# Router logits in one 128-row product, epsilon on GpSimd, filler products ahead of the first turned norm, and new orders in a cross-attention and mixture-of-experts kernel

**Profiler page.** One profiled execution on the slowest core, in us unless ns is written; L12 is line 12 of the kernel. 1 busy time (PEld: TensorE's weight loads), 2 busy tenths in 40 slices (PEclk: granted clock), 3 DMA queues, 4 the chain that ended last, 5 costly groups with the idle time before them and its releaser, 6 DMA issues.

```text
span 81.5 us, 1420 instructions
## 1 busy us (share of the span) xinstructions
PE 74.4 (91%) x464; PEld 64.0 (79%) x464; DVE 57.2 (70%) x150; ACT 43.0 (53%) x87; POOL 22.7 (28%) x45
## 2 busy tenths in 40 slices
PE   4999999944999999699999999999999999999940
PEld 4877678724897788378887998998889899999930
DVE  0008989999977999993495799980750997596360
ACT  1446988993993335369464713476453315763000
POOL 6020598879999807800000000000000000000000
PEclk9999999999999999999999999999999999999999
DMA  1899999920000000004999940006999963000024
GB/s 22 222 279 228 332 412 392 394 119 4 8 0 0 4 0 0 0 0 90 194 190 260 194 109 0 0 0 138 195 190 258 204 183 127 0 0 12 0 96 161
DMA packets 6599, 10.22 MB, mean 125 GB/s; under 512 B 808, under 2 KB 3520, under 8 KB 6592
## 3 DMA queue, kind: packets, MB, share of 16 engines
q1 hardware_dynamic: 6304, 9.99, 45.7%
q10 hardware_dynamic: 288, 0.14, 0.7%
HBM read 4.89 MB, written 1.05 MB: 73 GB/s over the span
## 4 chain that ended last, share of the span: by engine, by line
PE 72%; DVE 22%; issue 2%; DVEq 0%
PE bank_up L509 19%; PE bank_dn L631 14%; PE bank_up L521 4%; PE bank_mix L631 3%; PE bank_pT L679 3%; PE bank_pT L631 3%; DVE res L808 3%; PE bank_dn L530 3%; PE bank_nT L631 3%; PE bank_g L631 3%; PE bank_nT L571 3%; PE bank_g L509 3%; DVE stat L816 2%; DVE ve L822 2%; PE bank_dn L558 2%; PE bank_mix L558 2%
## 5 line engine op out<-in xcount | busy, mean ns | idle before, releaser
L391 ACT ACTIVATE h_hi<-scaled 128x512 fp32r<-128x512 f32 x16 | 10.0, 630 | 12.8 <-DVE scaled L879 10.3
L383 ACT ACTIVATE act<-bank_up,cols_in 128x512 f32<-128x512 f32 x16 | 10.8, 683 | 7.4 <-PE bank_up L509 7.4
L879 DVE TENSOR_TENSOR scaled<-score_all,act 128x512 f32<-128x512 f32 x16 | 10.6, 686 | 4.6 <-ACT act L383 4.5
L886 DVE TENSOR_TENSOR h_lo<-scaled,h_hi 128x512 fp32r<-128x512 f32 x16 | 10.8, 689 | 3.7 <-ACT h_hi L391 3.5
L509 PE MATMUL bank_up<-nT_hi,wup_hi 128*128 128x512 f32 x32 | 12.8, 402 | 0.0
L509 PE MATMUL bank_up<-nT_lo,wup_hi 128*128 128x512 f32 x32 | 12.6, 394 | 0.0
L509 PE MATMUL bank_up<-nT_hi,wup_lo 128*128 128x512 f32 x32 | 12.6, 393 | 0.0
L631 PE MATMUL bank_dn<-wdn_hi,h_hi 128*128 128x256 f32 x32 | 8.1, 284 | 0.0
L631 PE MATMUL bank_dn<-wdn_lo,h_hi 128*128 128x256 f32 x32 | 8.0, 281 | 0.0
L509 PEld LDWEIGHTS bank_up<-nT_hi,wup_lo 128*128 128x128 f32 x32 | 6.0, 188 | 1.4
L509 PEld LDWEIGHTS bank_up<-nT_hi,wup_hi 128*128 128x128 f32 x32 | 6.0, 188 | 1.0
(11 more groups left out here) (128 smaller groups left out, 174.9 us busy)
## 6 DMA issues: line engine op xcount, KB each, us to landing
score_all<-score_t SPq DMA_DIRECT2D x16, 256.0 KB, 5.0
res<-in_x_tok SPq DMA_DIRECT2D x4, 256.0 KB, 5.8
xt_in<-in_x_t SPq DMA_DIRECT2D x4, 256.0 KB, 6.3
wup_in<-in_wup SPq DMA_DIRECT2D x2, 512.0 KB, 7.1
wdn_in<-in_wdn SPq DMA_DIRECT2D x2, 512.0 KB, 7.7
out<-res SPq DMA_DIRECT2D x2, 256.0 KB, 3.0
out<-res SPq DMA_DIRECT2D x4, 128.0 KB, 1.8
ctx_in<-in_ctx_t SPq DMA_DIRECT2D x3, 128.0 KB, 3.8
```

The lines of the kernel that those rows point to most:

```text
L383: nc.scalar.activation(act[:, i % HS], bank_up[i % 2][:, :], ACT.Silu, bias=bup[:, i % E:i % E + 1]).then_inc(act_ready, 1)
L391: nc.scalar.activation(h_hi[:, i % NB], scaled[:, i % NB], ACT.Copy).then_inc(h_hi_ready, 1)
L879: nc.vector.tensor_tensor(scaled[:, i % NB], score_all[:, h, e], act[:, i % HS], ALU.mult).then_inc(scaled_ready, 1)
L886: nc.vector.tensor_tensor(h_lo[:, i % NB], scaled[:, i % NB], h_hi[:, i % NB].bitcast(F32), ALU.subtract).then_inc(h_lo_ready, 1)
```

**Timings so far.**

| | before |
|---|---|
| time, median of 2 runs | 83.88 us (83.74 to 84.02) |
| the profiled execution's own time | 83.62 us |
| its span | 81.5 us |
| TensorE busy | 74.4 us (91%) |
| VectorE busy | 57.2 us (70%) |
| ScalarE busy | 43.0 us (53%) |
| GpSimd busy | 22.7 us (28%) |
| last product of the chain ends | 77.5 us |
| mean of one `scale` and one `h_low` on VectorE, 128x512 | 686 and 689 ns |
| HBM read, written | 4.89 MB, 1.05 MB |

**Reference program.**

```python
def _L0_xattn_ref(teacher_logits, teacher_features, Wq, bq, Wk, bk):
    query = jnp.einsum('bnc,dc->bnd', teacher_features, Wq) + bq
    key = jnp.einsum('bnc,dc->bnd', teacher_features, Wk) + bk
    energy = jnp.einsum('bnd,bmd->bnm', query, key)
    attention = jax.nn.softmax(energy, axis=-1)
    return jnp.einsum('bln,bmn->blm', teacher_logits, attention)

def _L0_ffn_ref(x, Wg1, Wg2, Wup, bup, Wdown, bdown):
    xt = x.reshape(T, Dd)                      # T = 1024, Dd = 256
    logits = jnp.tanh(xt @ Wg1.T) @ Wg2.T      # (T, 8)
    _, top_idx = jax.lax.top_k(logits, 2)
    top_logits = jnp.take_along_axis(logits, top_idx, axis=1)
    top_scores = jax.nn.softmax(top_logits.astype(jnp.float32), axis=1)
    scores = jnp.zeros_like(logits).at[rows, top_idx].set(top_scores)
    up = jnp.einsum('td,ehd->teh', xt, Wup) + bup      # 8 experts, 128 hidden each
    h = jax.nn.silu(up)
    down = jnp.einsum('teh,eoh->teo', h, Wdown) + bdown
    return jnp.einsum('te,teo->to', scores, down).reshape(Bd, Sd, Dd)

x = x + _L0_xattn_ref(_layernorm(x), ctx, Wq, bq, Wk, bk)
x = x + _L0_ffn_ref(_layernorm(x), Wg1, Wg2, Wup, bup, Wdown, bdown)
```

**Patch.** The tanh of the gate is written to four groups of partitions, one for each tile of 128 tokens, 32 partitions apart, into a zeroed 128x128 tile. The second gate weight stands four times in a zeroed 128x32 tile, at the same partitions, in its own columns, so that one product gives the logits of all four tiles of a half. Variance plus epsilon moves from VectorE to GpSimd, for both norms. Ten products of zeros stand ahead of the first turned norm. All copies of queries and keys but the keys of batches 2 and 3 are now on VectorE (before, only query 1 was), two scalings of probabilities of batch 1 and one of batch 3 go to ScalarE, one of batch 2 stays there, and the call lists of all four engines are in a new order.

```diff
--- before.py
+++ after.py
@@ -78,7 +78,7 @@
-        wg2_t = sb("wg2_t", [E, E])
+        wg2_t = sb("wg2_t", [P, TT * E])
@@ -108,7 +108,7 @@
-        gate_t = sb("gate_t", [E, HT])
+        gate_t = sb("gate_t", [P, P])
@@ -216,7 +216,9 @@
-                    sp.dma_start(wg2_t[:, :], wg2).then_inc(d_wg2, 16)
+                    sp.wait_ge(wg2_zero, 1)
+                    for t in range(TT):
+                        sp.dma_start(wg2_t[t * Q:t * Q + E, t * E:(t + 1) * E], wg2).then_inc(d_wg2, 16)
@@ -246,6 +248,8 @@
+            pool.memset(wg2_t[:, :], 0.0).then_inc(wg2_zero, 1)
+            pool.memset(gate_t[:, :], 0.0).then_inc(gate_zero, 1)
@@ -258,14 +262,18 @@
             def rstd_2(b):
                 t = tiles(b)
-                pool.wait_ge(var2_ready, b + 1)
+                pool.wait_ge(stat2_step, 2 * (b + 1) * BT)
+                pool.tensor_scalar(ve2[:, t], mv2[:, t, 1], 1.0, EPS, ALU.mult, ALU.add).then_inc(ve2_ready, 1)
+                pool.wait_ge(ve2_ready, b + 1)
                 pool.tensor_tensor(rstd2[:, t], ve2[:, t], minus_half[:, t], ALU.pow).then_inc(rstd2_ready, 1)
             def rstd_1(b):
                 t = tiles(b)
-                pool.wait_ge(var1_ready, b + 1)
+                pool.wait_ge(stat1_step, 2 * (b + 1) * BT)
+                pool.tensor_scalar(ve1[:, t], mv1[:, t, 1], 1.0, EPS, ALU.mult, ALU.add).then_inc(ve1_ready, 1)
                 pool.tensor_scalar(nm1[:, t], mv1[:, t, 0], -1.0, 0.0, ALU.mult, ALU.add).then_inc(nm1_ready, 1)
+                pool.wait_ge(ve1_ready, b + 1)
                 pool.tensor_tensor(rstd1[:, t], ve1[:, t], minus_half[:, t], ALU.pow).then_inc(rstd1_ready, 1)
                 pool.wait_ge(nm1_ready, b + 1)
                 pool.wait_ge(rstd1_ready, b + 1)
@@ -294,27 +302,27 @@
                     nc.gpsimd.tensor_scalar(res[:, i, :], res[:, i, :], 1.0, shift1[:, i:i + 1], ALU.mult, ALU.add).then_inc(centred[b], 1)
-            wg1_parts()
             rstd_1(0)
             centre(0)
             rstd_1(1)
             centre(1)
+            rstd_2(0)
+            wg1_parts()
+            rstd_2(1)
             rstd_1(2)
             centre(2)
             wup_low(0)
-            rstd_2(0)
+            wup_low(1)
             rstd_1(3)
-            wup_low(1)
-            rstd_2(1)
             centre(3)
+            rstd_2(2)
             wdn_low(0)
+            wup_low(2)
+            wup_low(3)
+            rstd_2(3)
             wdn_low(1)
-            wup_low(2)
             wdn_low(2)
-            rstd_2(2)
             wdn_low(3)
-            rstd_2(3)
-            wup_low(3)
         @block.scalar
@@ -349,11 +357,15 @@
                 nc.scalar.activation(nT_hi[:, :, b * S:(b + 1) * S], bank_nT[:, :], ACT.Copy).then_inc(nT_hi_ready, 1)
             def gate_tanh(b):
+
                 sc.wait_ge(gate_done, b + 1)
+                if b == 0:
+                    sc.wait_ge(gate_zero, 1)
                 if b >= HB:
                     sc.wait_ge(logit_done, 1)
-                n = slice(b % HB * S, (b % HB + 1) * S)
-                nc.scalar.activation(gate_t[:, n], bank_g[0:E, n], ACT.Tanh).then_inc(gate_t_ready, 1)
+                for i in range(BT):
+                    t = b % HB * BT + i
+                    nc.scalar.activation(gate_t[t * Q:t * Q + E, :], bank_g[0:E, t * P:(t + 1) * P], ACT.Tanh).then_inc(gate_t_ready, 1)
             def gap_tanhs(h):
                 sc.wait_ge(gap_ready, h + 1)
@@ -396,12 +408,6 @@
                 nc.scalar.activation(prob[:, b, i], prob[:, b, i], ACT.Copy,
                                      scale=row_inv[:, b, i:i + 1]).then_inc(prob_ready[b], 1)
-            def query(b):
-
-                sc.wait_ge(d_cols, 16)
-                sc.wait_ge(qk_done, 2 * b + 1)
-                nc.scalar.activation(qk[:, b, 0], bank_qk[b][0][:, 0:S], ACT.Identity, bias=bq).then_inc(qk_ready[b][0], 1)
-
             def key(b):
                 sc.wait_ge(d_cols, 16)
@@ -420,81 +426,79 @@
             load_context()
             exp_table()
-            query(0)
-            key(0)
-            key(1)
             exp(0, 0)
             exp(0, 1)
-            query(2)
-            key(2)
             scale_prob(0, 0)
             scale_prob(0, 1)
+            key(2)
             exp(1, 0)
+            keep_turned(0)
+            key(3)
+            scale_prob(1, 0)
             exp(1, 1)
-            keep_turned(0)
+            scale_prob(1, 1)
             exp(2, 0)
-            query(3)
-            exp(2, 1)
-            key(3)
-            scale_prob(2, 0)
             keep_turned(1)
             wup_high(0)
+            exp(2, 1)
             wup_high(1)
+            wup_high(2)
+            scale_prob(2, 0)
+            scale_prob(2, 1)
+            nT_high(0)
+            keep_turned(2)
+            wdn_high(0)
             exp(3, 0)
-            exp(3, 1)
-            scale_prob(2, 1)
-            silu_table()
-            keep_turned(2)
-            nT_high(0)
-            wdn_high(0)
-            wdn_high(1)
-            wup_high(2)
-            keep_turned(3)
-            wup_high(3)
             nT_high(1)
             gate_tanh(0)
-            wdn_high(2)
+            exp(3, 1)
+            silu_table()
+            scale_prob(3, 1)
+            silu(0)
             gate_tanh(1)
-            silu(0)
+            wup_high(3)
             silu(1)
-            wdn_high(3)
+            keep_turned(3)
             silu(2)
             gap_tanhs(0)
             silu(3)
-            nT_high(2)
             score_rows(0)
             silu(4)
             score_high(0)
+            nT_high(2)
+            wdn_high(1)
             silu(5)
-            nT_high(3)
             silu(6)
             h_high(0)
             gate_tanh(2)
+            nT_high(3)
+            wdn_high(2)
+            h_high(1)
+            gate_tanh(3)
             silu(7)
-            gate_tanh(3)
-            h_high(1)
             silu(8)
             h_high(2)
+            silu(9)
+            gap_tanhs(1)
+            silu(10)
             h_high(3)
+            score_rows(1)
             h_high(4)
-            gap_tanhs(1)
+            wdn_high(3)
             h_high(5)
-            silu(9)
-            score_rows(1)
-            silu(10)
+            silu(11)
             h_high(6)
-            score_high(1)
-            silu(11)
+            silu(12)
             h_high(7)
-            silu(12)
             h_high(8)
             silu(13)
+            score_high(1)
+            silu(14)
             h_high(9)
             h_high(10)
             h_high(11)
-            silu(14)
+            h_high(12)
             silu(15)
-            h_high(12)
             h_high(13)
             h_high(14)
             h_high(15)
@@ -559,12 +563,19 @@
                                               prob_t[:, b, j], start=(j == 0), stop=(j == BT - 1))
                 mm.then_inc(mix_done, 1)
+            def keep_warm(n):
+
+                for _ in range(n):
+                    nc.tensor.matmul(bank_nT[:, 0:P], warm[:, :], warm[:, :], start=True, stop=True)
+
             def turn_norm(b):
                 if b == 0:
                     pe.wait_ge(qk_ready[1][1], 1)
                 else:
                     pe.wait_ge(nT_lo_ready, b)
+                if b == 0:
+                    keep_warm(10)
                 for i in range(BT):
                     pe.wait_ge(norm_ready[b], i + 1)
                     for k in range(BT):
@@ -582,7 +593,7 @@
                     pe.wait_ge(score_t_ready, b // HB)
                     pe.wait_ge(sT_ready, b // HB)
                 else:
-                    pe.wait_ge(gate_t_ready, b)
+                    pe.wait_ge(gate_t_ready, BT * b)
                 n = slice(b % HB * S, (b % HB + 1) * S)
                 for k in range(BT):
                     mm = split_product(bank_g[0:E, n], (wg1_hi[:, k], wg1_lo[:, k]),
@@ -591,13 +602,11 @@
             def logits(h):
-                pe.wait_ge(gate_t_ready, HB * (h + 1))
+                pe.wait_ge(gate_t_ready, TT * (h + 1))
                 if h == 0:
-                    pe.wait_ge(d_wg2, 16)
-                for t in range(TT):
-                    mm = nc.tensor.matmul(bank_g[:, t * E:(t + 1) * E], gate_t[:, t * P:(t + 1) * P], wg2_t[:, :],
-                                          start=True, stop=True)
-                mm.then_inc(logit_done, 1)
+                    pe.wait_ge(d_wg2, 16 * TT)
+                nc.tensor.matmul(bank_g[:, 0:TT * E], gate_t[:, :], wg2_t[:, :],
+                                 start=True, stop=True).then_inc(logit_done, 1)
             def turn_score(h):
@@ -686,67 +695,67 @@
             energy(0, 1)
             query_key(2)
             energy(1, 0)
-            energy(1, 1)
             query_key(3)
             turn_prob(0)
+            energy(1, 1)
             energy(2, 0)
-            energy(2, 1)
             mix(0)
             turn_prob(1)
+            energy(2, 1)
+            mix(1)
```

(127 more changed lines are left out.)

**Predicted.** The prediction took TensorE as the bound. Saving 1.45 us on logits and 0.7 us of wait, less 0.3 us for filler and idle and 0.3 us for new waits, gave about 1.6 us: 82.3 us, range 80.9 to 84.0 us.

**After the run.** New time over old: 1.0244, so slower.

| | before | after |
|---|---|---|
| time, median | 84.07 us (10 runs) | 86.39 us (11 runs) |
| ratio, with its 95% interval | | 1.0244 [1.0179, 1.0309] |
| the profiled execution's own time, its span | 83.62, 81.5 us | 85.30, 83.6 us |
| TensorE, VectorE, ScalarE, GpSimd busy | 74.4, 57.2, 43.0, 22.7 us | 74.3, 59.2, 43.1, 25.0 us |

The change made the kernel slower by 2.4%, about 2.0 us, where 1.6 us less was forecast. By the interval it is slower; whether by more than 2% is open. Executions of one kernel fall into groups 1 to 2 us apart, and every ratio here compares the faster executions of both sides, so it is not the quotient of the medians.

What follows compares the result with a forecast made beforehand.

Steps and rivals of the forecast that it cites:

- The logits term: Second gate's logits: one product, two passes of 0.12 us, replaces eight passes per half; two halves save 1.45 us.
- The filler term: Ten products of zeros ahead of the first turned norm: 1.15 us on TensorE, buying nothing since the clock is 1.00 already.
- The turned norm: First norm, turned for TensorE ahead of the first gate: expected 1.5 to 2 us earlier.
- the wait ahead of the first gate: Between turned norm and first gate only batch two's turn remains; ScalarE and VectorE copies leave about 1 us idle.
- 0.3 us behind: Start through first gate: filler and idle together cost some 0.3 us more than the 1.8 us wait they replace.
- the 0.7 us wait for the second half's norm: TensorE's wait near 34 us should go, since up products now stand ahead of the second half's norms: 0.7 us gained.
- new small waits: Allowance for new small waits, no place named: an estimated 0.3 us lost.
- VectorE's epsilon addition: Before the first norm: the addition held the path for 1.03 us and leaves it by moving to GpSimd.
- The named way to the other side: Last ten down products, 1.42 us each, run with VectorE nearly full; stalls and late first gate give 85.7 us; slower 0.10.

Runs made afterwards that it cites:

- the new parts in the old orders: Changed kernel with all engines' call lists put back; single logits product, epsilon on GpSimd and ten filler products kept: 82.42 us against 83.98 us before, ratio 0.985.

**Why the prediction was wrong.**

**The logits term held, a little small.** One product for the logits of a half was taken to save 0.73 us of TensorE, 1.45 us for both halves. With the new parts in the old orders the second half's logits held TensorE for 0.14 us instead of 0.98 us, 0.84 us less, and the whole kernel took 0.985 of the time before, 1.3 us less. That is all parts together, the filler among them. Four short tanhs in place of two do not appear on the path there.

**The filler term was too large, and its cost was put in the wrong place.** Ten products at the rate of the first 24 made 1.15 us; they took 0.56 us, since those 24 had run at half the later rate (0.114 against 0.056 us each). Nor did they cost 0.56 us: with them left out (and with edits to later calls of ScalarE and VectorE) the first up product came no earlier, as it waited for the weights that GpSimd splits. A wait of 0.42 us became one of 0.68 us. The forecast had no term for that wait.

**The turned norm came earlier as forecast** (17.62 against 19.37 us, 1.5 to 2 us forecast), and the wait ahead of the first gate was 0.9 us where 1 us was forecast. Up to the end of the second gate the kernel stood level with the one before, and 0.3 us behind was forecast.

**The step that failed was the last one: that the 0.7 us wait for the second half's norm goes, and that 0.3 us is enough for new small waits.** The wait for that norm went, but TensorE then waited 0.9 us for the scores, 0.7 us for a tanh, 0.4 us for a silu and 0.4 us for split weights, 2.4 us in all. The 0.3 us was an estimate that no row stood behind. The forecast looked at the lists of TensorE and VectorE and asked what each product was ready for. It did not lay GpSimd's list beside VectorE's, nor ask what stands ahead of each call in ScalarE's list. It counted VectorE's epsilon addition, 1.03 us for 2 columns, as work that leaves the path; the trace of before has a GpSimd split of 1.27 us beside it, and with the splits cut the addition took 0.17 us. It was the split that mattered, and it went on to block whatever VectorE did next to it. A second term was left at nothing: the time from the last addition to the end of the span grew by 0.8 us.

**The main cause: the new orders of calls cost about 3.3 us, against 1.3 us that the new parts gain.** With the new parts and the old call lists the kernel took 82.42 us against 83.98 us of before (ratio 0.985), and with the new lists the ratio is 1.0244. The lists also moved copies of queries and keys and scalings of probabilities between VectorE and ScalarE, and order and moves were not told apart. The 3.3 us are made of:

- *About 1.7 us of GpSimd's splits of the weights* (1.3 us each), which now run beside the first ranking and the first two scalings of the hidden units. In the ranking three operations of 0.19 us took 0.73, 1.20 and 0.97 us (in the kernel before only the first was slowed, to 0.94 us); the scalings took 1.49 and 1.79 us instead of 0.69 us. With the splits cut to a few columns these took 0.19 and about 0.7 us again and the kernel gained 3.6 us; the same cut gained 1.9 us in the kernel before. The difference is rough, as each gain is uncertain by about 1 us, and some 0.4 us of it is the first up product's wait for its split weights, which the cut removed as well. The Trainium skill, SBUF — State Buffer, section "Who interferes with whom", says that VectorE work with two SBUF inputs contends with a GpSimd instruction that reads SBUF, and that whoever is first holds the shared ports for its whole instruction. The trace agrees: `two` and `half_gap` end within 0.1 us of a GpSimd split, and a reduction with one input beside them keeps its 0.19 us. Yet one input is not enough to be spared: the epsilon addition of the kernel before has one too and was held up to the end of its split.
- *Part of this reached TensorE through ScalarE's order.* The tanh of the last gate stood behind a high-part copy that waited 1.95 us for the slowed scaling. With the tanhs, the turned norm and a silu moved ahead of those copies, the kernel took 84.71 us, 1.2 us less than changed (by the trace 1.5 us). The same move put one split later, so that the second scaling took 0.68 us again; how much each did is open. The 1.2 us is not to be added to the 1.7 us: with the splits cut, the wait was gone in the old list too.
- *The rest, about 1.6 us, is only in part located.* With the splits cut in both, the changed kernel took 82.06 us and the one before 81.47 us, where the parts should put it 1.3 us ahead. A tail of 3.7 us instead of 2.9 us after the last addition is 0.8 us of it. The other 0.8 us is not located: TensorE waited 0.9 us ahead of the first gate there, but the kernel before with the same cut waited 0.8 us for its turned norm. The filler may be part of it, since nothing hides its 0.56 us once the splits are short; that was not tried. The tail was first put down to the late stores of the first half; storing them 3.6 us earlier left it at 3.7 us. In five traces with the new orders a block of instructions is fetched among the last store packets, which end 2.7 to 2.9 us after the last addition; in three with the old orders none is, and they end after 2.2 us. The Trainium skill, Runtime: NRT & Kernel Launch, section "Instruction fetch mechanics", says that each sequencer fetches its next block over a DMA queue while it runs. The trace agrees so far as it shows instruction packets on queues of their own; that they delay the stores is argued, not shown.

**The named way to the other side was not the one that came.** It was the late down products starving behind a full VectorE. From 48.4 us on the chain shows TensorE end to end up to 78.7 us; the stretch from the first low down product is 1.45 us shorter than before, as one up product of 1.39 us was done ahead of it. Nothing was lost there.

**What to carry to other kernels.**

When calls are reordered, lay the lists of VectorE and GpSimd on one time axis: here a GpSimd pass of 1.3 us over SBUF held up VectorE operations of 0.19 us until its own end. That matters only where such an operation is on the path, as in a ranking or the first scaling of a half. Then ask of each call on an in-order engine which waiting call stands ahead of it. And measure parts and orders apart: here 1.3 us were gained and 3.3 us lost in one change. An experiment that reorders one engine can move another: look at where the other engines' work went before its gain is put down to one cause.

**What the runs showed of the hardware.**

Traces whose calls are the same up to that point differ by 0.8 to 1.5 us in when TensorE's first products change from their long to their short duration, behind the same 24 products on zeros. The second batch's query product in the trace of the changed kernel, then in that with eight later ScalarE calls reordered (min/median/max ns, first and last start):

```profile
L525 PE MATMUL bank_g<-ctx_in,wqk_in x2: 380/380/380, 4.8 to 5.0; 128*128 128x256 f32 x2
```

```profile
L525 PE MATMUL bank_g<-ctx_in,wqk_in x2: 634/634/634, 5.7 to 6.1; 128*128 128x256 f32 x2
```

The fourth query product starts at 9.05 us in one and at 10.55 us in the other (9.87 us in a third, with only two late output additions moved), and all later work is shifted by those 1.50 us, while the granted clock of that stretch reads 1.00, the 2.4 GHz level, in both. Whoever compares single traces has to set them to a point behind it first. The last packets of the stores are the other surprise: 0.8 us of tail that no compute engine's row explains.
